# Attention with its transposes two pairs of tiles behind the scores in place of one

## The diff under test

All of the attention's older work keeps its order, and is put two tiles further behind the scores: the transposes 4 tiles in place of 2, the values 6 in place of 4, the turned output 8 in place of 6. LAG, the steps ahead of the loop, follows TURN_OUT from 6 to 8. No buffer and no instruction's shape changes.

```diff
     PASSES = H // HP
     STEPS = HP * TILES
-    TURN, PV, TURN_OUT = 2, 4, 6
+    TURN, PV, TURN_OUT = 4, 6, 8
     LAG = TURN_OUT
```

## The program it belongs to

```python
qx, kx, vx = split_head(x @ Wq.T), split_head(x @ Wk.T), split_head(x @ Wv.T)
srel = srel_skew(jnp.einsum('bhnd,hmd->bhnm', qx, ex))
qk = (jnp.einsum('bhnd,bhmd->bhnm', qx, kx) + srel) * inv_dim
mask = 1000000000.0 * jnp.triu(jnp.ones((n, n), dtype=x.dtype), 1)
atten = jax.nn.softmax(qk - mask, axis=-1)
out = jnp.einsum('bhnm,bhmd->bhnd', atten, vx)
x = x + out.transpose(0, 2, 1, 3).reshape(b, n, d) @ Wp.T + bp
```

## Where the time went without the edit

| | |
|---|---|
| median of 3 runs | 672.01 us (670.81 to 675.52) |
| profiled execution, its own time | 670.72 us |
| its span in the profile | 668.8 us |
| busy share of the span | PE 85%, VectorE 65%, ScalarE 49%, GpSimd 29% |
| attention in that span | about 66 to 370 us |

### Profiler output for the unedited kernel

How to read it: one execution, slowest core, us unless ns; L and a number is a source line. 1 busy time by engine, 2 the same in 40 slices (tenths; PEclk the granted TensorE clock), 3 DMA queues, 4 the chain that set the end, 5 groups by cost and what they waited for, 6 DMA issues and landing times. The chain is left out here.

```text
span 668.8 us, 21773 instructions
## 1 busy us (share of the span) xinstructions
PE 567.6 (85%) x8300; PEld 361.0 (54%) x8300; DVE 434.5 (65%) x1241; ACT 327.6 (49%) x689; POOL 193.4 (29%) x165
## 2 busy tenths in 40 slices
PE   4608899999999999999999596958959869879786
PEld 2305566666666666666665554635646436456562
DVE  6524555666666665666665557857975796869767
ACT  2514455555555555555554422755732425567433
POOL 4025202222221222322200413005832331038412
PEclk9858999999999999999999887888997996979969
DMA  8972432244444323444400211110000100010001
GB/s 214 271 218 70 117 82 85 71 108 115 114 108 99 88 71 93 115 115 110 104 19 1 61 54 53 53 28 13 3 1 0 36 2 0 16 22 3 2 0 33
DMA packets 39957, 46.28 MB, mean 69 GB/s; under 512 B 6976, under 2 KB 31600, under 8 KB 39904
## 3 DMA queue, kind: packets, MB, share of 16 engines
q1 hardware_dynamic: 39904, 45.57, 25.5%
HBM read 38.35 MB, written 7.21 MB: 68 GB/s over the span
## 5 line engine op out<-in xcount | busy, mean ns | idle before, releaser
L567 ACT ACTIVATE pr<-psum,negm 128x32 f32<-128x32 f32 (+15 forms) x256 | 122.0, 487 | 128.1 <-DVE negm L526 125.2
L601 PE MATMUL psum<-rel,qd 128*32 128x32 f32 (+15 forms) x2048 | 163.3, 404 | 19.4 <-DMA qs<-q_parts 19.4
L526 DVE TENSOR_REDUCE negm<-psum 128x1 f32<-128x32 f32 (+15 forms) x256 | 111.5, 441 | 92.1 <-PE psum L611 86.8
L499 POOL TENSOR_TENSOR qd<-qr,cst 128x512 f32<-128x512 f32 (+1 forms) x32 | 76.2, 2381 | 243.4 <-PE psum L635 183.6
L621 PE MATMUL psum<-cst,pr 128*128 128x128 f32 x640 | 98.6, 285 | 0.5 <-DVE pt L532 0.4
L621 PEld LDWEIGHTS psum<-cst,pr 128*128 128x128 f32 x640 | 68.0, 141 | 21.1 <-issue 12.7
L532 DVE COPY pt<-psum 128x128 f32<-128x128 f32 (+3 forms) x128 | 62.2, 486 | 24.0 <-PE psum L621 23.8
L607 PE MATMUL psum<-ks,qs 96*32 96x32 bf16 (+15 forms) x1024 | 77.3, 284 | 0.0
L573 ACT ACTIVATE pt<-psum 128x128 f32<-128x128 f32 (+3 forms) x128 | 55.5, 433 | 27.3 <-PE psum L621 26.3
L1468 PE MATMUL psum<-ex_sb,c_xnT 128*128 128x512 f32 x128 | 61.7, 632 | 3.4 <-DVE res L1015 3.4
L601 PEld LDWEIGHTS psum<-rel,qd 128*32 128x32 f32 x2048 | 40.6, 111 | 44.2 <-DMA qs<-q_parts 19.6
(11 more groups left out here) (178 smaller groups left out, 791.3 us busy)
## 6 DMA issues: line engine op xcount, KB each, us to landing
qr<-q_late SPq DMA_DIRECT2D x16, 768.0 KB, 6.7
rel<-in_relx SPq DMA_DIRECT2D x16, 272.0 KB, 5.8
qr<-q_late SPq DMA_DIRECT2D x16, 256.0 KB, 4.1
q_parts<-qpt SPq DMA_DIRECT2D x12, 256.0 KB, 4.0
qs<-q_parts SPq DMA_DIRECT2D x16, 192.0 KB
cum_l<-in_head_sel SPq DMA_DIRECT2D x8, 376.0 KB
qs<-q_parts SPq DMA_DIRECT2D x16, 128.0 KB
k_parts<-kpt SPq DMA_DIRECT2D x12, 128.0 KB, 4.2
```

The source lines that it names most:

```text
L499: nc.gpsimd.tensor_tensor(qd[i][:, blocks, :].rearrange("p k (b a) -> p b k a", a=QB), qr[i][:, :, :].rearrange("p b (k a) -> p b k a", a= ...
L526: nc.vector.tensor_reduce(negm[:, m % STEPS:m % STEPS + 1], s_bank[m % S_BANKS][:, 0:(n + 1) * TQ], AX.X, ALU.max, negate=True).then_inc(m ...
L567: nc.scalar.activation(pr[n][:, 0:(n + 1) * TQ], s_bank[m % S_BANKS][:, 0:(n + 1) * TQ], ACT.Exp, bias=negm[:, m % STEPS:m % STEPS + 1]).t ...
L601: nc.tensor.matmul(s[row:row + 32, 0:w], qd[i][:, first // QB, 32 * c:32 * c + 32], rel[i][:, N - first:N - first + w], start=True, stop=F ...
```

## Measured

New time over old: 1.0545, so slower.

| | before | after |
|---|---|---|
| median | 673.57 us (4 runs) | 710.04 us (4 runs, 707.14 to 712.92) |
| ratio, 95% interval | | 1.0545 (1.0480 to 1.0609) |
| profiled execution, its own time | 670.72 us | 708.77 us |
| its span | 668.8 us | 706.9 us |
| first matmul after the attention | 370.57 us | 408.68 us |

What follows compares the result with a forecast made beforehand. The prediction took TensorE to bound the attention. Waits of 10.5 us at 15 borders and 1.1 us after the last head, less 1.5 us of small waits, made 10.1 us slower: 682 us, range 677 to 687.

Steps and rivals of the forecast that it cites:

- TensorE bounds the attention: In the attention, TensorE is busy 39.80 of 40 us at full clock, its work already running back to back.
- More distance can win back some 1.5 us of small waits: Between an exponential and its transposes: at most 0.2 us in 40 to win, some 1.5 us over the stage.
- Row 2's values wait for ScalarE's copy: At head borders, values wait for the copy of tile 11: about 0.7 us per head, 10.5 us for 15 borders.
- The last wait: After the last head, no small scores cover row 2's wait for the copy: about 0.7 + 0.4 = 1.1 us.
- I see no second wait: At the other borders larger scores stay in between, so no further wait was expected; no size given.
- the change removes no instruction: In the attention, the change takes away no work and can only expose a wait; no size given.
- The strongest way to the other side: At head borders, ScalarE's copy isn't late and the 1.5 us go: about 670.5 us; chance 0.16 for within 1%.

## Afterwards

### Why the prediction was right in direction and wrong in size

The prediction put the loss at 10 us, and it was 36.5 us. The main cause is one that the prediction didn't have: where the loop's code lies. The change also takes the steps ahead of the loop from 6 to 8. The body of TensorE's loop then starts later in its program, and is no longer kept: 22 instruction packets are moved from 105 to 330 us where before moved none, TensorE stands idle for 3.4 to 3.7 us at every second return of the loop, and its granted clock falls to the half level (0.50, 1.2 of 2.4 GHz) right after. Moving that code on with 48 dummy matmuls, in TensorE's program alone, ended the attention 22.1 us earlier, of the 38.1 us that it had lost, and the ratio to before was 1.0336 in place of 1.0545. Moving the code of the kernel before, with its old distances, by 33 of them ended its attention 54.7 us later. The dummies' own work, 1.0 to 1.4 us ahead of the first score, isn't the cause: the same kind of edit cost one kernel much and gave the other much back.

The Trainium skill, in "Runtime: NRT & Kernel Launch", section "Instruction fetch mechanics", says that instructions come in blocks of 16 KiB, 256 instructions each, that TensorE's memory for them has 128 KiB, and that a taken branch whose target isn't in the current window of two pages waits until the target page is fetched. The trace agrees with the block (0.36 MB in 22 packets) and with a wait at the return (3.43 us). It doesn't agree with a window of two pages for TensorE, and here the measurement decides: the kernel before records 6,080 matmuls in eight passes, 760 in a pass, and as many weight loads, and its loop returned from 105 to 330 us without one packet. An estimate from that page's figures: these 1,520 instructions are 5.9 blocks of the 8, and with their waits and register instructions they may lie in seven or eight, as they happen to start, so that a shift could lose a block. No run here measured the size of that memory or the length of the body, so this is a reading of why the place matters, and it leaves open why only every second return is hit.

Point by point:

- **TensorE bounds the attention, so waits on it are paid in full.** Right: the span grew by as much as the attention's end came later, 38.1 us.
- **More distance can win back some 1.5 us of small waits.** Right: TensorE's idle time in the attention outside the waits listed in the profile fell from about 1.6 to 0.2 us.
- **Row 2's values wait for ScalarE's copy, about 0.7 us once per head, 10.5 us for 15 borders.** Right, in place and in size. The wait was 0.77 us, its chain the one foretold: the last tile's maximum and exponential, then the copy. With the code moved on by 48 dummies a head took 20.00 us where before took 19.30 (158.69 less 138.69, and 131.16 less 111.86, between the values of row 2): 0.70 us, as the small waits went. Putting the copy ahead of the exponential took the wait to 0.25 us.
- **The last wait, with no small scores to cover it, about 1.1 us.** It was 1.19 us.
- **"I see no second wait" and "the change removes no instruction": this is the step that failed.** Both sentences look at the order of the work alone, and the sum of 10.5, 1.1 and less 1.5 us has no term for where the code lies. The order showed no second wait for a semaphore, and there was none. But LAG = TURN_OUT stood in the diff, and the prediction gave the two more steps ahead of the loop no cost. From its first score to the first matmul behind it the attention took 317.1 us before and 354.8 after, 37.7 more. TensorE's idle time in it grew by 24.6 us: 12.8 of waits for the copy (13.6 less 0.8) and 13.3 of stands put down to "issue" (15.3 less 2.0), less the 1.5 us of small waits. Its busy time for the same 6,080 matmuls grew by 13.1 us, from 310.4 to 323.5. A large part of that is the half clock: a head with a long stand takes 27.0 us, 7.0 more than the 20.00, and only 3.7 to 4.0 of them are stands. So the missing term was some 26 us, the stands and the longer busy time together. With the 48 dummies the busy time was 311.9 us, and the stands at the returns were gone.
- **The strongest way to the other side** (the copy isn't late) didn't occur.

The waits don't simply add. Putting the copy first gave 14.4 us at the attention's end where the loop was kept, and 4.1 us where it was not: there the stands took back 4.0 of 8.3 us.

What stays open: by how many instructions a loop may move before it is lost, and why the code's place costs some 22 to 26 us in one place and 55 us in another. Only three places of the loop's code beside that of before were run.

### What to carry to other kernels

Where a long loop is unrolled by hand, a change of what is peeled ahead of it moves its code, and that can cost more than the change itself: here some 26 us against some 11 us of waits. The sign is an idle time put down to "issue" at the loop's return together with packets on the instruction queue deep in the loop, where the three kernels whose loop was kept moved none. A second rule held to a tenth of a microsecond: follow each consumer back through the program order of the engine that feeds it, and take the place where the least work stands between, here the two smallest tiles of a head.

### What was unexpected of the hardware

- A loop of some 39 us and 1,520 recorded matmuls and weight loads a pass ran without one instruction packet for 225 us; with two more steps ahead of it, 22 packets of 16 KB came in the same stretch, 9 in every second pass.
- A stand of 3.43 us at the loop's return was followed by 5.6 us at the half-level clock (0.50): eight matmuls of 288 columns took 1.19 us, against 0.69 us.
- The first passes have stands of their own, one of 2.0 us before and two of 2.55 us with 48 dummy matmuls ahead. The code's place alone doesn't set them: with the same TensorE program and the copy first there was one, of 1.1 us, at the same matmul as the first of the two, in the middle of a row's values. No run shows what caused them.
